# The mixing branch reaches the layers' result by accumulating transfers begun by POOL, in place of a sum on DVE

## What was changed

The tile branch, its loads on SP and the joining sum on DVE go. POOL begins, for each chunk, a transfer that adds the chunk of gate_branch onto the chunk of XT in SBUF; each waits for the one before it. DVE's add_branches waits for that transfer and reads XT.

```diff
-        branch = sb("branch", [P, KT, CHUNK])
...
-        joined = signal("joined", 1)
...
-            def load_branch(n):
-                earlier(sp, x1_ready, n)
-                sp.dma_start(branch[:, :, :], m["gate_branch"][:, :, n * CHUNK:(n + 1) * CHUNK]).then_inc(branch_in.sem, 16)
...
             load_rows(0)
-            load_branch(0)
...
                 load_rows(n)
-                load_branch(n)
...
                     load_rows(n + 4)
-                    load_branch(n + 4)
...
+        @block.gpsimd
+        def _(pool):
+            def add_branch(n):
+                earlier(pool, branch_in, n)
+                pool.dma_start(XT[:, :, n * CHUNK:(n + 1) * CHUNK], m["gate_branch"][:, :, n * CHUNK:(n + 1) * CHUNK],
+                             accum_op=ALU.add).then_inc(branch_in.sem, 16)
+
+            for n in range(CHUNKS):
+                add_branch(n)
...
-            def join_branches(n):
-
-                now(dve, branch_in, n)
-                v.tensor_tensor(branch[:, :, :], branch[:, :, :], XT[:, :, n * CHUNK:(n + 1) * CHUNK], ALU.add)\
-                    .then_inc(joined.sem, 1)
...
             def add_branches(n):
 
                 earlier(dve, dense_done, n, back=4)
-                now(dve, joined, n)
+                now(dve, branch_in, n)
                 for kt in range(KT):
                     now(dve, turned, n, kt + 1)
-                    v.tensor_tensor(x1[:, n % 4, kt, :], ps[:, 2 + kt, :], branch[:, kt, :], ALU.add)\
+                    v.tensor_tensor(x1[:, n % 4, kt, :], ps[:, 2 + kt, :], XT[:, kt, n * CHUNK:(n + 1) * CHUNK], ALU.add)\
                         .then_inc(x1_ready.sem, 1)
...
-            join_branches(0)
             add_branches(0)
...
-            join_branches(1)
             add_branches(1)
...
-            join_branches(2)
             add_branches(2)
...
-                if there(n + 3):
-                    join_branches(n + 3)
```

## What the kernel has to compute

```python
xn = _layernorm(x, axis=-1)
x = x + _L0_attn_ref(xn, ...) + _L0_ffn_ref(xn, ...)   # mixing branch; two layers of windowed attention and gated MLP
xn = _layernorm(x, axis=-1)
x = x + _L1_attn_ref(xn, ...) + _L1_ffn_ref(xn, ...)   # RWKV recurrence with projections; dense product
# _L1_attn_ref: k = xn @ Wk.T; v = r = xn @ Wr.T; y = wkv_scan(-exp(time_decay), time_first, k, v)
#               (sigmoid(r) * y) @ Wo.T
```

## Baseline

| | |
|---|---|
| time, median of 3 runs | 2000.24 us |
| profiled execution | 1999.35 us, span 1997.6 us |
| PE busy | 1778.2 us (89%) |
| DVE busy | 1264.2 us (63%) |
| ACT busy | 1125.7 us (56%) |
| POOL busy | 584.1 us (29%) |
| last of 40 slices, tenths | PE 6, DVE 7, ACT 4, POOL 0 |

### Its profile

How to read it: one execution, slowest core, us unless ns; L and a number is a source line. 1 busy time by engine, 2 the same in 40 slices (tenths; PEclk the granted TensorE clock), 3 DMA queues, 4 the chain that set the end, 5 groups by cost and what they waited for, 6 DMA issues and landing times. The chain is left out here.

```text
span 1997.6 us, 33175 instructions
## 1 busy us (share of the span) xinstructions
PE 1778.2 (89%) x10296; PEld 932.2 (47%) x10296; DVE 1264.2 (63%) x2781; ACT 1125.7 (56%) x2440; POOL 584.1 (29%) x799
## 2 busy tenths in 40 slices
PE   3569999869999999999999999999999999667886
PEld 3534444325545455454454554545545445224555
DVE  7544535255866857658567586585765856238987
ACT  4823334336655666556666665566655665337774
POOL 1427565502413224133142241322413314100000
PEclk9879999979999999999999999999999999878998
DMA  3641312140111211202212311021120210211100
GB/s 100 178 122 49 96 53 85 65 92 22 43 42 21 63 34 29 61 7 58 69 26 53 87 43 42 21 63 34 29 61 7 58 42 1 64 45 53 64 21 32
DMA packets 74621, 106.76 MB, mean 53 GB/s; under 512 B 8512, under 2 KB 50240, under 8 KB 74304
## 3 DMA queue, kind: packets, MB, share of 16 engines
q1 hardware_dynamic: 74560, 106.01, 20.6%
HBM read 57.53 MB, written 14.90 MB: 36 GB/s over the span
## 5 line engine op out<-in xcount | busy, mean ns | idle before, releaser
L1827 ACT ACTIVATE norm_work<-masked,neg_top 128x256 f32<-128x256 f32 x512 | 254.5, 498 | 151.9 <-DVE neg_top L1647 85.9
L1927 POOL TENSOR_SCALAR norm_work<-norm_work,inv_sums 128x256 f32<-128x256 f32 x512 | 248.1, 497 | 277.8 <-DVE inv_sums L1655 277.8
L1936 POOL TENSOR_TENSOR wide<-hidden,wide 128x512 bf16<-128x512 f32 x96 | 126.2, 1320 | 579.3 <-ACT wide L1865 579.3
L1647 DVE CUSTOM_DVE_ANT_0 masked<-banks,mask 128x256 f32<-128x256 f32 x496 | 187.8, 418 | 56.5 <-PE banks L1364 54.3
L94 PE MATMUL banks<-oT,layer_parts 128*128 128x512 bf16 (+1 forms) x512 | 195.5, 382 | 6.3 <-DVE oT L1707 4.6
L95 PE MATMUL banks<-oT,layer_parts 128*128 128x512 bf16 (+1 forms) x512 | 194.6, 380 | 0.0
L96 PE MATMUL banks<-oT,layer_parts 128*128 128x512 bf16 (+1 forms) x512 | 194.6, 380 | 0.0
L1381 PE MATMUL banks<-ident,norm_work 128*128 128x128 f32 x1024 | 155.6, 284 | 25.2 <-ACT wide L1834 14.7
L1364 PE MATMUL banks<-kT,q_hat 64*128 64x256 f32 x1024 | 147.6, 408 | 6.2 <-DVE kT L1599 6.2
L1381 PEld LDWEIGHTS banks<-ident,norm_work 128*128 128x128 f32 x1024 | 110.4, 142 | 82.1 <-POOL norm_work L1927 44.8
L1397 PE MATMUL banks<-wide,V 128*64 128x128 f32 x2048 | 143.8, 280 | 0.0
(11 more groups left out here) (321 smaller groups left out, 3667.5 us busy)
## 6 DMA issues: line engine op xcount, KB each, us to landing
halves_swapped<-raw SPq DMA_DIRECT2D x256, 128.0 KB, 2.3
rope<-in_rope SPq DMA_DIRECT2D x64, 256.0 KB, 4.9
whole_layer<-in_weights SPq DMA_DIRECT2D x16, 523.0 KB, 5.4
next_layer<-apart SPq DMA_DIRECT2D x16, 261.5 KB, 4.2
tk_x<-in_x SPq DMA_DIRECT2D x8, 512.0 KB, 3.7
hankel<-lags SPq DMA_DIRECT2D x8, 512.0 KB, 6.9
layer_parts<-lags SPq DMA_DIRECT2D x8, 512.0 KB, 7.3
gate_branch<-ACC SPq DMA_DIRECT2D x8, 512.0 KB, 3.2
```

The lines of the kernel that those rows point to most:

```text
L1647: v.tensor_tensor_reduce(masked(u, e), ps[:, bank, at:at + 2 * WINDOW], mask_first[:, :] if first and w == 0 else mask[:, :], 1.0, -MASKED ...
L1827: f(probs[:, u % (DEEP + 1), e, :], masked(u, e), ACT.Exp, scale=-1.0, bias=neg_top[:, u % DEEP, e:e + 1], accum_out=sums[:, w, h:h + 1]). ...
L1927: g.tensor_scalar(probs[:, u % (DEEP + 1), e, :], probs[:, u % (DEEP + 1), e, :], inv_sums[:, w, 2 * p + e:2 * p + e + 1], 1.0, ALU.mult, ...
L1936: g.tensor_tensor(hh[0:rows, LO, j, :], hidden[0:rows, j % 2, :], hh[0:rows, HI, j, :], ALU.subtract)\
```

## Expected

The prediction took DVE's order in the recurrence stage as the bound, with a turn of 25.92 us. It summed 2000.2 - 5.7 (sums removed) + 1.1 (later first mean) = 1995.6 us, range 1993.2 to 2001.2 us.

## On the chip

Run time stayed within half a per cent, down by 0.2%.

The kernel after takes 1996.74 us (median of 20 runs, 1993.36 to 1998.05) against 2000.28 us (20 runs, 1998.19 to 2002.28): a ratio of 0.998, with a 95% interval of 0.9973 to 0.9986, so 2.8 to 5.4 us faster.

What follows compares the result with a forecast made beforehand.

Steps and rivals of the forecast that it cites:

- faster by over 0.2%: Whole kernel: the outcome given chance 0.56, against 0.31 for within 0.2% and 0.13 for slower by over 0.2%.
- PE and ACT would move up with DVE: Loop turns: PE's wait for xn (15.2 us over five) and ACT's for new_v (12.8 us) leave room for it.
- five of the eight sums lay on the path: Recurrence stage: five removed sums stand in loop turns and gain 5 x 1.13 = 5.7 us; the other three gain nothing.
- chunk 2's sum, Chunk 1's sum: Ahead of the loop: removing it gains nothing, as it ends in a wait for PE already 8.00 us long.
- prologue's loss of about 1.1 us: Stage start: PE's first mean begins about 1 us later than 1745.74, entered in the sum as +1.1 us.
- the first accumulation: Chunk 0's transfer, the only one that can hurt: 9 to 10 us estimated, with x1 needing 1.3 us more.

## Review

### Why the prediction was nearly right in sum, and wrong in two of its steps

The forecast was 1995.6 us, in a range of 1993.2 to 2001.2, and faster. Measured were 1996.74 us against 2000.28: 3.5 us gained where 4.6 were forecast. The outcome called likeliest, faster by over 0.2% (chance 0.56), is not settled: the median is 0.18% faster, and the interval 0.14 to 0.27%. That the sum came so near is in part luck: it counted one sum too few (1.13 us) and put nothing for a loss of 1.07 us at the end, and the two all but cancel.

**The main cause is that DVE's joining sum left the path that sets a turn.** DVE runs the recurrence stage in order and set its pace; the sum held up what followed by 1.13 us, and a turn (one pass of the stage's loop over the chunks) fell from 25.92 to 24.78 us. This was shown both ways round: with the sum left out and the old loads kept, four turns took 99.12 us, exactly as with the whole change, and the kernel was 2.6 to 6.6 us faster than before; with the accumulating transfers kept and an instruction of the sum's size put back, four turns took 103.67 us (before 104.02), a turn 25.92 us again, and the time came to 2000.37 us, a ratio of 1.000 to before (0.9991 to 1.0009). The transfers bring no gain of their own beyond that interval; they are what lets the sum go.

**That PE and ACT would move up with DVE held.** PE's wait for xn (the normalised chunk) and ACT's for new_v (a product that DVE forms when it mixes a chunk), 15.2 and 12.8 us over five turns before, were still there after, at 9.1 us over four and 7.1 us over five. The turn became shorter by the whole 1.13 us, so no other engine had become the one that sets the pace.

**That five of the eight sums lay on the path was wrong: it was six.** The prediction gave nothing for chunk 2's sum, which stands ahead of the turns, because a long wait of DVE for PE follows (it named one of 8.00 us; the one behind chunk 2's sum, at the centring of chunk 2, is 11.17 us). It looked at the wait and not at what PE itself was waiting for. PE's key products of chunk 1 need the bank that DVE's differences (`above`) read, and DVE came to those behind the sum. The timeline of the kernel before, sum, differences, key products and centring:

```profile
1776.52 1.22 DVE L2184 TENSOR_TENSOR branch<-branch,XT 128x1024 f32<-128x1024 f32 x1
...
1781.66 1.23 DVE L2222 TENSOR_TENSOR above<-banks,states 128x1024 f32<-128x1024 f32 x1
...
1782.99 2.90 PE L2128 MATMUL banks<-xn,WkT 128*128 128x512 f32 x3 [6.50 <-DVE above L2222]
...
1794.06 1.28 DVE L2201 TENSOR_TENSOR dc_centred<-x,banks 128x512 f32<-128x512 f32 x2 [11.17 <-PE banks L2112]
```

So DVE waited for PE, which had waited for DVE, and without the sum the centring of chunk 2 came 1.01 us sooner after PE's first mean. Four idle sums put at that place in the kernel after made the stretch 4.52 us longer and the kernel 4.4 us slower (medians), though DVE still had that long wait (11.73 us) behind them. Chunk 1's sum was rightly counted as worth nothing: from PE's first mean to the centring of chunk 1 it takes 22.06 us before and 22.04 after, and over the six profiled kernels 22.04 to 22.06 or 23.12 to 23.37 us, either with the sum and without it. Before, PE worked from 1756.15 us to the end of chunk 1's mean without a break.

**The prologue's loss of about 1.1 us came in the size forecast, but not by the way forecast.** The prologue is the part of the stage ahead of its loop. The prediction had the first accumulation land after 9 to 10 us and hold up x1, the sum that PE's first mean reads; that the size still came right is luck. DVE waited 6.70 us for it, where it had waited 5.65 us for the plain load, and x1 was ready 2.2 us before PE could use it (1746.26 to 1748.41). What came late was the weights. The DMA issues between 1735 and 1748 us, before and then after (transfer, issuing queue, count, KB each, median us to landing):

```profile
WkT<-in_WkT SPq DMA_DIRECT2D x1, 256.0 KB, 3.3
...
disha<-in_disha SPq DMA_DIRECT2D x1, 128.0 KB, 4.4
```

```profile
XT<-gate_branch POOLq DMA_DIRECT2D x2, 512.0 KB, 7.2
WkT<-in_WkT SPq DMA_DIRECT2D x1, 256.0 KB, 5.2
...
disha<-in_disha SPq DMA_DIRECT2D x1, 128.0 KB, 5.0
```

In the three profiled kernels where an accumulation runs beside the weights, WkT lands in 5.2 to 5.3 us, and in the three without one in 3.3. SP also issues the loads more slowly there: the first two of 256 KB take 0.64 to 1.10 us each in all three, and 0.43 and 0.47 in the others. SP's timeline in the kernel after; before, the same five issues took 0.43 to 0.47 us each (a single long one, 1.53 us, fell on the load ahead of them, which took 0.49 us here):

```profile
1738.72 1.71 SPq L2060 DMA_DIRECT2D time_cols<-in_decay_cols  x1
1740.47 0.81 SPq L2060 DMA_DIRECT2D WkT<-in_WkT  x1
1741.32 0.90 SPq L2060 DMA_DIRECT2D WrT<-in_WrT  x1
1742.27 0.53 SPq L2060 DMA_DIRECT2D dense<-in_weightT  x1
1742.84 0.53 SPq L2060 DMA_DIRECT2D WoT<-in_WoT  x1
```

The last load, disha, was issued 5.20 us into the stage before and 5.71 us after, though SP has one load fewer ahead of it; with its landing 0.6 us later that is the 1.07 us. Over the six profiled kernels PE's first mean starts 10.71, 11.07 and 11.51 us into the stage with the accumulation beside the weights, and 9.64, 9.66 and 9.90 us without.

With chunk 0 loaded and summed as before and the other transfers held until the weights had landed, the mean started at 9.90 us in place of 10.71, and the kernel's median was 1.3 us lower, 1995.45 us; the intervals of the two times overlap, so the trace carries this. Whether it is the accumulating that costs the weights this, or only a transfer of 512 KB on a second queue, no run separates. The Trainium skill says (DMA: Bandwidth & Descriptors, section SWDGE vs HWDGE vs iDMA) that queues filled by software and those filled by hardware are different ones inside a DMA engine, which serves them in turn. The trace agrees as far as it goes: with both queues at work WkT, on SP's, landed in 5.2 us in place of 3.3. It does not show the turns being taken.

**A loss of 1.07 us at the end was not foreseen.** From the fifth sink (a sink is DVE's addition of gate_below_zero, once in a turn) to the end the kernel after takes 75.19 us, the one before 74.12. PE's second to last output product stretches there, and DVE's last sink waits 1.03 us for ACT behind it, where before it did not wait. Timeline of PE, before and then after:

```profile
1978.83 5.27 PE L2152 MATMUL banks<-WoT,o 128*128 128x256 f32 x16 [6.72 <-DVE o L2271]
...
1990.13 3.62 PE L2152 MATMUL banks<-WoT,o 128*128 128x256 f32 x16
```

```profile
1975.26 6.41 PE L2153 MATMUL banks<-WoT,o 128*128 128x256 f32 x16 [5.60 <-DVE o L2266]
...
1987.69 3.62 PE L2153 MATMUL banks<-WoT,o 128*128 128x256 f32 x16
```

The same 16 products take 3.62 us in the last row, at the higher clock: PE has worked without a break since 1984.79 us before and 1982.35 after. All four profiled kernels that have no sum in the turns show 6.41 to 6.47 us for this group, and the two that have it 5.27 and 5.65. The granted clock over this group was 0.57 of 2.4 GHz after (1975.2 to 1981.7 us) and 0.70 before (1978.8 to 1984.2), each a mean of stretches at 1.2 and at 2.4 GHz. Why shorter turns leave PE at the lower level for longer there was not tried and stays open.

**The account.** Six sums of 1.13 us are 6.8 us; the two losses of 1.07 us leave 4.6, and the profiled stage became 4.10 us shorter. The 0.5 us between lies where PE's clock moved its products. From the centring of chunk 2 to the first sink, with one sum gone, only 0.33 us was gained: PE's 16 products of xn with WkT and WrT there took 9.85 us after, at a granted clock of 0.72, and 9.04 before, at 0.79. From the first to the second sink it was the other way, 7.14 us at 1.00 after and 8.83 at 0.81 before, and 1.49 us were gained. The medians differ by 3.5 us, with an interval of 2.8 to 5.4 us that holds this. That the profiled spans differ by only 2.5 us comes from the stage's start, 1.60 us later; over the six profiled kernels, with the same code ahead of the stage, it lay between 1736.10 and 1737.70 us, in no relation to the transfers.

### What to carry to other kernels

A wait of engine A for engine B does not prove that A's earlier work is free: follow what released B, since it may be A's own work further back, and then an instruction ahead of it can count almost in full (here 4.52 of 4.99 us). When a sum is moved from a busy engine into an accumulating transfer, price the prologue by what else is on the DMA engines at that moment; here 0.5 MB beside the weights cost 1.07 us of a gain of 6.8, and with chunk 0 left to the plain load and the transfers held until the weights had landed the trace has 0.81 us of it back.

### What the runs showed of the hardware that was not expected

An accumulating transfer of 512 KB from DRAM onto SBUF took 1.4 us longer to land, in the median, than a plain load, far from twice its time. The transfers of the kernel after (length of POOL's issue in ns, min/median/max, first and last start; then us from issue to landing, min/median/max); the eight plain loads of the branch before took 4.0/4.8/5.7 us to land:

```profile
L2090 POOL DMA_DIRECT2D XT<-gate_branch x8: 1087/1087/1252, 1738.3 to 1787.7; - x8
...
DMA to landing us min/median/max: 6.0/6.2/8.4
```

The eight ran one after another, begun 6.3 to 8.7 us apart, and were all over in the first 60 us of the stage's 257. The other surprise is the slower issue of SP's loads beside the first of them, 0.64 to 1.10 us for one of 256 KB in place of 0.43 and 0.47, in all three profiled kernels with an accumulation there and in none of the three without.
